# One order of steps for all engines becomes one order for each engine, with transforms and evictions split into single operations

### What is the reference?

```python
# layer 0, per image: C, H, W = 96, 56, 56; 3 heads of 32; window 7
x0 = group_norm(x)
q, k, v = split(w_qkv @ x0 + b_qkv)                      # per head
attn = softmax(conv7x7([q * scale, k], w_dm) + b_dm + bias_table, axis=49)
out = sum_i attn[i] * shifted(v, i)                      # 49 shifts
x = x + w_proj @ out + b_proj
# layer 1, on 3136 tokens of 96 channels
t = x.T
z = layer_norm(t)
q, k, v = split(z @ Wqkv + bqkv)                         # 6 heads of 16
t = t + ((q @ k.T) * 16**-0.5 @ v) @ Wff + bff           # linear attention
h = relu(qlinear(layer_norm(t), W1, b1))                 # fp8-rounded operands, hidden 384
t = t + qlinear(h, W2, b2)
```

### What was edited?

Each engine gets a list of its own, written out step by step; `run` takes the engine's name. The four `transform` steps of a head are divided into single operations (a third number), and VectorE's evictions of planes 3 and 5 into the two operations that read the PSUM bank (`evac`) and the rest (`evac_rest`). No operation is added or left out. The parts of the lists for taps, weights, convolution and softmax are new in their order, as are the stages after them.

```diff
-def order():
-
-    out = [("taps_dve",), ("v_pow",), ("raw", 0, 0), ("raw", 0, 1), ("v_scaled",), ("taps_first",), ("raw", 0, 2), ("sum_sq",),
-           ("raw", 0, 3), ("v_turn",), ("taps_last",),
-           ("xfp", 0), ("xfp", 1), ("xfp", 2), ("largest",), ("xfp", 3), ("scales",)]
-    out += [("w", ZERO), ("values", 0), ("values", 1), ("values", 2), ("spin_raw", 3), ("qk", 0, 0), ("v_out", 0), ("v_out", 1), ("v_out", 2), ("low", ZERO), ("comb", HALF)]
-    early = {(0, 0): [("w", HALF), ("qk", 0, 1), ("comb", TWO), ("xf", 0, 1)], (0, 1): [("xf", 0, 2)], (0, 2): [("xf", 0, 3)], (0, 5): [("xf", 1, 0), ("v_split", 1)],
-             (1, 0): [("xf", 1, 1)], (1, 5): [("xf", 2, 0)], (2, 0): [("xf", 2, 1)]}
-    late = {(0, 0): [("comb", MTWO)], (0, 1): [("comb", ONE)], (0, 2): [("comb", MONE), ("bias",)],
-            (0, 3): [("raw", 1, 1)], (0, 4): [("raw", 1, 3), ("v_split", 0)], (1, 1): [("xf", 1, 2)], (1, 3): [("xf", 1, 3), ("raw", 2, 1)],
-            (1, 4): [("raw", 2, 3)], (2, 1): [("xf", 2, 2)], (2, 3): [("xf", 2, 3)],
-            (0, 5): [("v_split", 2)], (0, 6): [("v_split", 3)]}
-    mid = {(0, 3): [("raw", 1, 0)], (0, 4): [("raw", 1, 2)], (1, 3): [("raw", 2, 0)], (1, 4): [("raw", 2, 2)]}
-    prep = 0
-    for h in range(NH):
-        for k in range(NP):
-            out.append(("conv", h, k, 0))
-            if h or k:
-                out.append(("evac", h - (k == 0), (k - 1) % NP))
-            out += early.get((h, k), [])
-            if h and 1 <= k < 5:
-                out.append(("soft_max", 4 * h - 5 + k))
-            out += mid.get((h, k), [])
-            if GROUPS[k] == 2:
-                out.append(("conv", h, k, 1))
-            more = {0: (3, 4), 2: (5,), 3: (6,)}.get(k, ()) if h == 0 else ()
-            out += [("values", n) for n in more]
-            if h == 0 and k + 2 < NP:
-                out.append(("w", k + 2))
-            ahead = NP * h + k + 2
-            if ahead < NP * NH:
-                out.append(("qk", *divmod(ahead, NP)))
-            out += [("v_out", n) for n in more]
-            if h and 1 <= k < 5:
-                out.append(("soft_exp", 4 * h - 5 + k))
-            if h and 2 <= k < 6 and (h, k) != (NH - 1, INF - 1):
-                out.append(("probs", 4 * h - 6 + k))
-            if (h, k) == (NH - 1, INF):
-                out.append(("probs", 4 * h - 1))
-            out += late.get((h, k), [])
-            if h == 1 and k == 0:
-                out += [("image_bias",), ("quantise",)]
-            elif (h, k) in PREP_SLOTS:
-                out.append(("prep", prep))
-                prep += 1
-    g = UNITS - 4
-    out += [("token_pads",), ("evac", NH - 1, INF), ("spin", 8), ("soft_max", g), ("soft_max", g + 1), ("spin", 8), ("soft_exp", g),
-            ("soft_exp", g + 1), ("spin", 6), ("probs", g), ("probs", g + 1), ("spin", 5), ("soft_max", g + 2), ("soft_max", g + 3)]
-    for k in range(NCH):
-        for what, behind, *m in AV:
-            t = k - behind
-            if what == "value_sum":
-                out += [("value_sum", t * ZG + m[0])] + ONCE.get(t * ZG + m[0], [])
-            elif t >= 0:
-                out.append((what, t, *m))
-    out += TAIL
-    out.append(("gram_sum",))
-    for c in range(CHAIN):
-        out += [("warm", 3), ("chain", c)]
-    for k in range(NCH + 3):
-        for what, behind, *m in SLOT:
-            if what == "warm":
-                out.append((what, behind))
-            elif what == "attn":
-                out += [("attn", t) for t in (range(2) if k == 0 else (k + 1,)) if t < NCH]
-            elif 0 <= k - behind < NCH:
-                out.append((what, k - behind, *m))
-    return out
-
-
-ORDER = order()
+ORDER = {
+    "PE": """
+        raw 0 0, raw 0 1, raw 0 2, largest, v_turn, raw 0 3, w 0, values 0, values 1, values 2, spin_raw 3, conv 0 0 0, w 1,
+        conv 0 0 1, w 2, values 3, w 3, conv 0 1 0, conv 0 1 1, raw 1 0, values 4, conv 0 2 0, conv 0 2 1, values 5, w 4,
+        conv 0 3 0, conv 0 3 1, raw 1 1, values 6, w 5, raw 1 2, conv 0 4 0, raw 1 3, w 6, prep 0, conv 0 4 1, conv 0 5 0,
+        conv 0 5 1, conv 0 6 0, conv 1 0 0, prep 1, conv 1 0 1, conv 1 1 0, soft_max 0, soft_max 1, conv 1 1 1, prep 2, conv
+        1 2 0, conv 1 2 1, probs 0, prep 3, conv 1 3 0, probs 1, raw 2 0, prep 4, soft_max 2, soft_max 3, raw 2 1, conv 1 3
+        1, raw 2 2, conv 1 4 0, probs 2, conv 1 4 1, raw 2 3, prep 5, conv 1 5 0, conv 1 5 1, probs 3, conv 1 6 0, conv 2 0
+        0, conv 2 0 1, conv 2 1 0, conv 2 1 1, soft_max 4, soft_max 5, conv 2 2 0, conv 2 2 1, probs 4, prep 6, conv 2 3 0,
+        soft_max 6, probs 5, conv 2 4 0, conv 2 3 1, probs 6, soft_max 7, conv 2 4 1, conv 2 5 0, conv 2 5 1, conv 2 6 0,
+        prep 7, probs 7, spin 8, soft_max 8, soft_max 9, spin 8, spin 6, spin 5, probs 8, probs 9, soft_max 10, spin_v 2,
+        value_sum 0, soft_max 11, value_sum 1, value_sum 2, spin_v 2, spin_v 2, value_sum 3, probs 10, probs 11, project 0,
+        value_sum 4, value_sum 5, tok_t 0, value_sum 6, project 1, value_sum 7, value_sum 8, tok_t 1, value_sum 9, value_sum
+        10, project 2, value_sum 11, value_sum 12, tok_t 2, gram 0, project 3, value_sum 13, value_sum 14, gram 1, value_sum
+        15, tok_t 3, project 4, gram 2, value_sum 16, tok_t 4, fill 4, value_sum 17, value_sum 18, gram 3, project 5,
+        value_sum 19, value_sum 20, tok_t 5, gram 4, project 6, fill 4, tok_t 6, fill 12, fill 4, fill 6, gram 5, warm 3,
+        fill 1, gram 6, warm 3, chain 0, chain 1, chain 2, warm 3, chain 3, warm 3, attn 0, warm 2, warm 2, warm 2, attn 1,
+        ln2 0, ln2 1, warm 2, warm 2, warm 2, warm 2, warm 2, warm 2, warm 2, xq 0, attn 2, hidden 0 0, xq 1, attn 3, ln2 2,
+        ln2 3, warm 2, warm 2, warm 2, warm 2, hidden 1 0, warm 2, attn 4, ffn_out 0, xq 2, attn 5, hidden 2 0, warm 2, warm
+        2, warm 2, xq 3, ln2 4, warm 2, warm 2, warm 2, ffn_out 1, hidden 3 0, ln2 5, attn 6, ffn_out 2, xq 4, warm 2, warm
+        2, warm 2, hidden 4 0, ln2 6, ffn_out 3, warm 2, xq 5, warm 2, warm 2, hidden 5 0, ffn_out 4, xq 6, warm 2, warm 2,
+        warm 2, warm 2, warm 2, hidden 6 0, warm 2, warm 2, ffn_out 5, warm 2, warm 2, warm 2, warm 2, warm 2, warm 2,
+        ffn_out 6""",
+    "ACT": """
+        taps_first, sum_sq, raw 0 0, raw 0 1, raw 0 2, v_scaled, v_turn, raw 0 3, taps_last, w 0, qk 0 0, qk 0 1, v_out 0, w
+        1, w 2, w 3, v_out 1, v_out 2, v_out 3, qk 0 2, qk 0 3, v_out 4, evac 0 0, evac 0 1, evac 0 2, w 4, raw 1 0, raw 1
+        1, qk 0 4, qk 0 5, qk 0 6, v_out 5, v_out 6, w 5, raw 1 2, raw 1 3, v_split 0, w 6, qk 1 0, qk 1 1, evac 0 4, qk 1
+        2, prep 0, prep 1, image_bias, v_split 1, soft_max 0, soft_max 1, qk 1 3, qk 1 4, qk 1 5, evac 1 0, evac 1 1, prep
+        2, prep 3, qk 1 6, probs 0, v_split 2, v_split 3, probs 1, raw 2 0, evac 1 2, soft_max 2, raw 2 1, soft_max 3, prep
+        4, raw 2 2, probs 2, evac 1 4, prep 5, raw 2 3, qk 2 0, probs 3, qk 2 1, qk 2 2, qk 2 3, soft_max 4, qk 2 4, qk 2 5,
+        soft_max 5, evac 2 0, probs 4, evac 2 1, evac 2 2, probs 5, soft_max 6, probs 6, qk 2 6, evac 2 4, soft_max 7, prep
+        6, prep 7, probs 7, soft_max 8, soft_max 9, probs 8, probs 9, value_sum 0, soft_max 10, value_sum 1, soft_max 11,
+        value_sum 2, probs 10, probs 11, value_sum 3, value_sum 4, value_sum 5, value_sum 6, value_sum 7, value_sum 8,
+        tok_split 0, value_sum 9, value_sum 10, value_sum 11, value_sum 12, gram 0, tok_split 1, value_sum 13, value_sum 14,
+        tok_split 2, value_sum 15, gram 1, gram 2, value_sum 16, tok_split 3, value_sum 17, value_sum 18, gram 3, tok_split
+        4, value_sum 19, value_sum 20, gram 4, tok_split 5, tok_split 6, gram 5, gram 6, ln2 0, ln2 1, xq 0, hidden 0 0,
+        hidden 0 1, xq 1, ln2 2, ln2 3, hidden 0 2, hidden 1 0, hidden 1 1, ffn_out 0, xq 2, hidden 1 2, hidden 2 0, hidden
+        2 1, hidden 2 2, xq 3, ln2 4, ffn_out 1, hidden 3 0, hidden 3 1, ln2 5, hidden 3 2, ffn_out 2, xq 4, hidden 4 0, ln2
+        6, hidden 4 1, hidden 4 2, xq 5, ffn_out 3, hidden 5 0, hidden 5 1, xq 6, ffn_out 4, hidden 5 2, hidden 6 0, hidden
+        6 1, ffn_out 5, hidden 6 2, ffn_out 6""",
+    "DVE": """
+        v_pow, taps_dve, xfp 0, xfp 1, largest, xfp 2, scales, xfp 3, low 0, qk 0 0, comb 1, comb 2, w 1, comb 3, w 2, qk 0
+        1, xf 0 1 0, xf 0 1 1, w 3, xf 0 1 2, qk 0 2, comb 4, xf 0 2 0, xf 0 2 1, quantise, xf 0 2 2, xf 0 2 3, comb 5, xf 0
+        3 0, xf 0 3 1, w 4, w 5, evac 0 3, evac_rest 0 3, xf 1 0 0, w 6, xf 1 0 1, xf 1 0 2, bias, xf 1 1 0, xf 1 1 1, evac
+        0 5, evac_rest 0 5, evac 0 6, xf 1 1 2, xf 1 2 0, xf 1 2 1, xf 1 2 2, v_split 0, xf 1 2 3, xf 1 3 0, xf 1 3 1,
+        soft_max 0, soft_max 1, v_split 1, soft_exp 0, soft_exp 1, probs 0, probs 1, soft_max 2, soft_exp 2, v_split 2,
+        v_split 3, evac 1 3, soft_max 3, soft_exp 3, probs 2, evac_rest 1 3, xf 2 0 0, xf 2 0 1, xf 2 0 2, evac 1 5, probs
```

(155 more changed lines are left out.)

### Where does the old version spend its time?

One profiled execution on the slowest core, in us unless ns is written; L12 is line 12 of the kernel. 1 busy time (PEld: TensorE's weight loads), 2 busy tenths in 40 slices (PEclk: granted clock), 3 DMA queues, 4 the chain that ended last, 5 costly groups with the idle time before them and its releaser, 6 DMA issues.

```text
span 282.2 us, 5044 instructions; the slowest of 8 cores (271.4 to 282.2 us)
## 1 busy us (share of the span) xinstructions
PE 243.1 (86%) x1921; PEld 162.1 (57%) x1921; DVE 188.6 (67%) x426; ACT 120.9 (43%) x249; POOL 67.5 (24%) x100
## 2 busy tenths in 40 slices
PE   1898998989997993989995999889798989899972
PEld 0335876755565661656773675568686746566641
DVE  2686749981559996588887689965446561378762
ACT  1029423233353524434123231467676822078881
POOL 8621000220113111111211111000423441135542
PEclk9955589959799997899998699977779999999998
DMA  6830000000000748779700099018800000000111
GB/s 163 203 88 4 1 0 0 2 0 0 2 1 0 181 54 163 261 141 191 135 2 0 0 170 138 0 27 145 142 2 2 2 0 0 2 1 24 51 42 57
DMA packets 28133, 16.92 MB, mean 60 GB/s; under 512 B 25646, under 2 KB 26889, under 8 KB 28061
## 3 DMA queue, kind: packets, MB, share of 16 engines
q1 hardware_dynamic: 28110, 16.61, 28.9%
HBM read 13.93 MB, written 6.01 MB: 71 GB/s over the span
## 4 chain that ended last, share of the span: by engine, by line
PE 41%; issue 24%; DVE 16%; POOL 11%; ACT 6%; POOLq 0%; DVEq 0%; ACTq 0%
PE bank L732 11%; POOL qkl L585 4%; PE bank L806 3%; PE bank L869 3%; PE bank L627 3%; PE bank L784 2%; PE bank L694 2%; PE bank L874 2%; PE bank L676 2%; PE bank L711 2%; PE bank L881 2%; POOL trs L604 2%; DVE tok L1373 2%; PE bank L815 1%; DVE ah L1160 1%
## 5 line engine op out<-in xcount | busy, mean ns | idle before, releaser
L732 PE MATMUL bank<-qkh,wch 128*98 128x419 f16 x156 | 57.5, 369 | 1.7 <-POOL qkl L585 1.7
L732 PE MATMUL bank<-qkl,wch 128*98 128x419 f16 x156 | 56.8, 364 | 0.0
L732 PE MATMUL bank<-qkh,wcl 128*98 128x419 f16 x156 | 56.7, 363 | 0.0
L585 POOL TENSOR_TENSOR qkl<-pl,qkh 128x465 f16<-128x465 f32 x18 | 20.7, 1151 | 119.8 <-ACT qkh L916 119.8
L732 PEld LDWEIGHTS bank<-qkh,wch 128*98 128x98 f16 x156 | 20.8, 133 | 15.3 <-issue 4.3
L732 PEld LDWEIGHTS bank<-qkh,wcl 128*98 128x98 f16 x156 | 20.7, 133 | 10.0
L919 ACT ACTIVATE z_sb<-bank,sc 32x144 f32<-32x144 f32 (+1 forms) x63 | 23.6, 375 | 5.1 <-PE bank L806 3.9
L732 PEld LDWEIGHTS bank<-qkl,wch 128*98 128x98 f16 x156 | 20.9, 134 | 8.3 <-issue 0.2
L1019 ACT ACTIVATE ex<-ex,sc 98x392 f32<-98x392 f32 x12 | 7.5, 622 | 39.2 <-DVE ex L1312 39.2
L627 PE MATMUL bank<-x 96*128 96x512 bf16 x57 | 18.6, 467 | 5.9 <-DMA x<-in_x 5.9
L806 PE MATMUL bank<-ah,ring 100*128 100x48 f16 x392 | 20.9, 191 | 2.8 <-ACT z_sb L919 2.8
(11 more groups left out here) (206 smaller groups left out, 463.7 us busy)
## 6 DMA issues: line engine op xcount, KB each, us to landing
ring<-v_strips SPq DMA_DIRECT2D x14, 504.0 KB
v_strips<-v_image SPq DMA_DIRECT2D x1, 3255.0 KB
v_image<-ring SPq DMA_DIRECT2D x1, 1176.0 KB
out<-xo SPq DMA_DIRECT2D x7, 168.0 KB, 2.1
ah<-in_L_conv_w_dm SPq DMA_DIRECT2D x1, 600.2 KB
pl<-in_L_conv_w_dm SPq DMA_DIRECT2D x1, 600.2 KB, 12.1
x<-in_x SPq DMA_DIRECT2D x1, 504.0 KB, 5.1
x<-in_x SPq DMA_DIRECT2D x1, 336.0 KB, 6.6
```

Source lines behind the costliest of these rows:

```text
L585: e.tensor_tensor(qkl[:, k, :], pl[:, k, :], qkh[:, k, :], ALU.subtract).then_inc(qk_lo, 1)
L732: last = e.matmul(conv_bank(gg), wt[:, weight(k, part), y * 2 * NO:(y + 1) * 2 * NO], rhs, start=(part == 0 and y == 0 and term == 0), sto ...
```

### What were the times without the change?

| what | value |
|---|---|
| time, median of 2 runs | 282.01 us |
| time of the profiled execution | 284.25 us |
| span of the profiled execution, slowest core (core 3) | 282.2 us |
| spans of the 8 cores | 271.4 to 282.2 us |
| mean granted clock, core 0 and core 3 | 0.955 and 0.886 |
| TensorE busy | 243.1 us (86%) |
| VectorE busy | 188.6 us (67%) |
| ScalarE busy | 120.9 us (43%) |
| GpSimd busy | 67.5 us (24%) |

### What did the forecast say?

The prediction took TensorE to bound the kernel from about 60 to 175 us, losing time in waits for VectorE and the lower clock after them. It summed 282 - 6 - 4 - 1 - 1 = 270 us, range 261 to 279 us.

### Did it help?

New time over old: 0.9287, so faster.

The new kernel takes 261.56 us (median of 11 runs, 260.57 to 263.93) against 282.91 us before (10 runs). The ratio is 0.9287, with a 95% interval of 0.9225 to 0.935, a gain of 21.35 us between the medians. The medians are of all executions, while the ratio leaves out those in which the cores of one die ran longer at a lower clock, so it is not quite the quotient of the medians (0.9245). The profiled execution of after took 261.78 us, its slowest core 259.8 us.

A forecast was written before the change was run, and what follows sets the result against it.

The forecast's parts named there:

- What bounds the kernel: From about 60 to 175 us TensorE bounds the kernel, while VectorE has spare time in most windows.
- Two long waits at `soft_max`, of which 6 us should go: TensorE's waits for VectorE's probs subtraction, 4.9 and about 3.4 us, 8.3 us together: minus 6 us.
- a rest of 2 us, at `soft_max` 3: About 2 us of the 8.3 us of waits remain, since soft_max 3 comes soon after probs 1.
- 4 us of clock given back in heads 1 and 2: Two 20 us windows holding the long waits, at clock 0.83, lost 6.8 us; shorter gaps give 4 us back.
- No change in the start up to 60 us and in the rest of head 0: Start, to 60 us: VectorE's earlier quantising casts cancel the better order's gain at the 2.9 us tap-combination wait: no change.
- The seam between the convolutions and the value sums, 1 us: Before the value sums, a value sum starts ahead of the last soft_max: minus 1 us.
- Token and feed-forward stages, 1 us: The token and feed-forward stages interleave a little tighter: minus 1 us.
- The danger that VectorE becomes the limit in head 0: Head 0's convolutions: VectorE limits, new 4 us TensorE gaps bring the 0.80 clock, the saved 12 us are spent: 284 us.

### Why was the prediction right in its direction and range, and short by 8 us?

The prediction was 270 us in a range of 261 to 279; 261.56 us lies just inside. It forecast a gain of 12 us and 21.35 us came. That the time lies in the range is luck in part: none of the terms covers the 10 us that came in the first head. The main cause of the gain is this: the new lists take away waits of TensorE, and with them stretches of half clock that followed them on most cores, in head 0 above all. Head 0, the convolution of the first head, went from 54.1 to 44.0 us. Head 0 put back into the old order in all lists costs 10.6 us of the 21.35 (272.13 us), and the same stage in the new order with everything else old gives 11.7 us (270.65 us against 282.38). The value sums in the old order, all else new, cost 7.2 us (268.78 us), heads 1 and 2 4.1 us (265.66 us), and the feed-forward stage in the old order saves 2.4 us (259.13 us). The four add up to 19.5 us.

Point by point:

- **What bounds the kernel.** The prediction said that TensorE bounds the convolutions and loses time there in waits for VectorE, and that was right. In head 0 it has no wait at all after the change, and its 44.0 us there are 44.0 us of matmuls.
- **Two long waits at `soft_max`, of which 6 us should go.** The two, 8.3 us together, are gone, but waits of 3.0, 1.8 and 1.5 us stand nearby in the new order, so about 2 us went. The prediction had named a rest of 2 us, at `soft_max` 3; it was 6.3 us, and elsewhere. Two of the new waits are at transposes back (`probs`): VectorE does two units' `soft_max` ahead of the first `soft_exp`, and the first unit's division is not done when TensorE wants it. The third is at the first `soft_max` of head 1's logits, which VectorE finishes late, behind five transform operations that the new list moved ahead. This is the danger that the prediction saw for head 0; it came in heads 1 and 2.
- **4 us of clock given back in heads 1 and 2.** Right. The prediction reckoned 6.8 us lost to the clock there and took 4 of them back. With the old order and the waits kept but filled with useless matmuls, the two heads shortened by 5.2 us and the kernel took 276.83 us; the new kernel still has a clock of 0.96 in head 1, 0.04 x 41.8 = 1.7 us, so that about 3.5 us came back. Waits and clock together, heads 1 and 2 gave 6.9 us by the windows where 10 were forecast (TensorE is idle 3.2 us less and busy 3.7 us less there), and the kernel lost 4.1 us with these two heads alone put back into the old order.
- **No change in the start up to 60 us and in the rest of head 0.** This is the step that failed most. The prediction weighed the 2.9 us wait for tap combinations against VectorE's casts that come earlier, and set both to nothing. In fact all of head 0's waits went (2.9 us for tap combinations, 1.5 us for the low part of a plane, 0.6 us at a transpose), and with them a clock of 0.88: the stage went from 54.1 to 44.0 us, about half by waits and half by clock. The clock alone is 5.2 us of that, as two cores of the kernel before show, which wait equally long (48.9 us at 0.98, 54.1 at 0.88). It had read the 0.80 clock of the window from 60 to 80 us and used it only for the case in which the kernel gets slower.
- **The seam between the convolutions and the value sums, 1 us.** Right: 11.7 to 10.9 us.
- **Token and feed-forward stages, 1 us.** Both halves were wrong in size and they differ in sign. The value sums went from 41.0 to 34.3 us: in the old order waits of 1.4 and 1.5 us are each followed by half clock on the slowest core, 0.83 over the stage, against 1.00 in the new order. The feed-forward stage went from 42.1 to 44.8 us; put back into the old order within the new kernel it takes 41.9 us.
- **The danger that VectorE becomes the limit in head 0.** It did not come true. VectorE is busy 34.5 of 44.0 us there, against 35.0 of 54.1 before.

That each engine has its own list mattered in head 0. With VectorE's new list for that stage alone and all other engines in the old order the kernel took 281.48 us, since two waits of together 4.6 us for VectorE's low parts of the planes appeared instead. Steps of TensorE or ScalarE had to move with it; which of the two lists is needed was not tried. Which single move within head 0 gives most was not tried.

The clock explains rather more than half of the gain: 5.2 us in head 0, 5.2 us in heads 1 and 2, and 3.7 us in the value sums are 14.1 us that it cost before, less the 1.7 us that it still costs in head 1, 12.4 of 21.35 us. The 5.2 us of heads 1 and 2 are shown by the run that filled the waits, in which only the clock changed there. The other two are read from cores with the same instructions at two clocks; no run set the clock in these stages. TensorE's busy time says nearly the same: from the start of head 0 to the end of the value sums the slowest core is 24.5 us shorter, busy 14.0 us less with the same matmuls and idle 10.5 us less. What puts some cores at half clock behind a wait and leaves others at full clock stays open.

The Trainium skill, "TensorE: Matmul & The Clock Gate", part 1, says that the engine's clock is either full or half, 2.4 or 1.2 GHz, by how busy the engine has been, and names a third state of 13/16 for a die on which three cores or more run dense matmuls. The traces agree with the two levels: on all 8 cores, before and after, the granted clock is 1.0 or 0.5 at any time and never 13/16. The low one follows waits here, as the one of 2.0 us in head 0 before.

### What carries over to other kernels?

- Price a wait of TensorE with the clock that follows it. In this kernel two waits of 4.9 and 3.4 us cost another 5.2 us, and waits of 1.4 to 2.0 us were followed by the lower clock on most cores too; so look at the granted clock stage by stage and then for the small wait ahead of each drop, not only for the longest waits.
- Where engines take their steps from one common order, a new order of one engine alone may only move the wait (281.48 us with VectorE's new list alone in head 0, 270.65 us with all new lists there). A schedule is changed across engines, and each stage of it judged by itself: here the last stage was better left alone, 259.13 us.

### What was not expected of the hardware?

- The half clock followed quite short waits. Ahead of the drop in the value sums stands a wait of 1.4 us, ahead of that in head 0 one of 2.0 us. It did not follow each of them: two cores of before have the same 2.0 us wait and no drop, and after the change waits of 1.8 and 1.5 us in head 2 are followed by none.
- The clock in the start cost nothing that can be measured. The slowest core of before ran its first 34.0 us at a clock of 0.69, that of after its first 33.5 us at 1.00, and the start took the same time within 0.5 us; TensorE waits or spins for the other engines there.
- Cores of one execution with the same instructions and the same waits differ by up to 10.8 us in span (271.4 and 282.2 us before), by the clock granted to them in head 0 and in the value sums. After the change, with fewer waits, they lie within 5.3 us (254.5 to 259.8 us), and up to 3.9 us of that arise in the start (29.7 to 33.5 us).
